# Near bias of an attention kernel: from 256 products of one head to 128 products of two heads, spread by GpSimd with masks

### What does this kernel compute?

```python
b, l, e = q.shape                                   # 1, 4096, 256
qkv = q @ in_proj_weight.T + in_proj_bias           # split into qh, kh, vh: 16 heads of 16
qh = qh / math.sqrt(d)
scores = jnp.einsum('bhid,bhjd->bhij', qh, kh)
rel = jnp.clip(pos[None, :] - pos[:, None], -K, K) + K            # K = 64
bias_r = jnp.einsum('bhid,rd->bhir', qh, rel_pe)                  # 129 rows of rel_pe
bias = jnp.take_along_axis(bias_r, rel, axis=-1)
attn = jax.nn.softmax(scores + bias, axis=-1)
out = jnp.einsum('bhij,bhjd->bhid', attn, vh)
```

### What was edited?

A slab's 256 offsets hold each query offset twice modulo 128. The kernel after makes one product for each of 128 residues u with a slice of a circular table, for two heads at once (64 columns), 8 products in each chunk. ScalarE copies them to circle, which holds the bias of both heads by query. POOL spreads circle into slabs: two multiplications with a mask of zeros and ones (band), one for each half of a slab, once to near_window in bf16 for the maxima and once to near_bias in f32 for the scores, which now holds two chunks and not two heads. The slices are relative to the last or the first row of rel_pe, whichever the keys hold, with the change now in the middle of the tile of the query's own keys: the score products change from one set of keys to the other at a cut half a tile earlier, and the first four products for the maxima of each chunk get one product more, of half_q (the second half of each tile of queries, copied by POOL) with 128 columns of the table. The bias runs 18 blocks ahead of the chunk and not 9, so the last 18 chunks have none of it, where the last 9 had none. VectorE no longer places the table, and its near_add takes its slab by constants and not by registers.

```diff
--- before.py
+++ after.py
@@ -44,14 +44,19 @@
 ROWS = TERMS * D
 MROWS = 2
 VW = D + 1
-WIN_TILES = TILES + TPC - 1
+WIN_TILES = TILES + TPC
 SLAB = 2 * P
 PAD = CLIP
 PAIRS = TILES // 2
 QUADS = TILES // 4
-BLOCK_U = SLAB // CHUNKS
+BLOCKS = 2 * CHUNKS
+BLOCK_U = P // BLOCKS
 BLOCK_W = BLOCK_U - 1 + P
 UG = BLOCK_U // 2
+CIRCLE = 2 * P - 1
 def project_heads(nc, x_T, w_in_T, b_in, pe_edges, rel_T, table, keys, q_parts, k_parts, v_wide):
...
@@ -246,19 +250,11 @@
             def cut_table():
                 dve.wait_ge(table_in, 16)
-                for start, width, first in ((0, PAD, 0), (PAD, 2 * CLIP - 1, 1), (PAD + 2 * CLIP - 1, P, 2 * CLIP),
-                                            (R_COLS, P, 0), (R_COLS + P, CLIP - 1, 1)):
-                    if first in (0, 2 * CLIP):
-                        src = table_raw[:, first:first + 1].to_broadcast([D, width])
-                    else:
-                        src = table_raw[:, first:first + width]
-                    ins = dve.tensor_copy(ext[:, start:start + width], src)
-                ins.then_inc(table_step, 1)
-                dve.wait_ge(table_step, 1)
-                dve.tensor_scalar(ext[:, 0:R_COLS], ext[:, 0:R_COLS], table_raw[:, 2 * CLIP:2 * CLIP + 1], None,
-                                  ALU.subtract)
-                dve.tensor_scalar(ext[:, R_COLS:], ext[:, R_COLS:], table_raw[:, 0:1], None,
-                                  ALU.subtract).then_inc(table_step, 1)
+                left, right = table_raw[:, 0:1], table_raw[:, 2 * CLIP:2 * CLIP + 1]
+                dve.tensor_scalar(ext[:, 0:P], table_raw[:, 1:P + 1], right, None, ALU.subtract)
+                dve.tensor_scalar(ext[:, P:CIRCLE], table_raw[:, 1:P], left, None, ALU.subtract)
+                dve.tensor_scalar(ext[:, CIRCLE:], left.to_broadcast([D, P]), right, None, ALU.subtract
+                                  ).then_inc(table_step, 2)
                 dve.wait_ge(table_step, 2)
                 dve.tensor_copy(ext_part[:, 0, :], ext[:]).then_inc(table_cut, 1)
                 dve.wait_ge(table_cut, 1)
...
@@ -349,14 +333,16 @@
         queries = [sb(f"queries{i}", [ROWS + MROWS, CH], BF16) for i in range(2)]
         max_queries = [sb(f"max_queries{i}", [ROWS, CH], BF16) for i in range(2)]
         values = [sb(f"values{i}", [P, TILES, VW]) for i in range(2)]
-        head_q = sb("head_q", [ROWS, 2, N + SLAB], BF16)
-        near_bias = sb("near_bias", [P, 2, TILES + 2, SLAB])
+        pair_q = sb("pair_q", [ROWS, 2, N], BF16)
+        circle = sb("circle", [P, 2, 2, N + 2 * PAD])
+        band = sb("band", [P, 2, P])
+        near_bias = sb("near_bias", [P, 2, TPC + 2, SLAB])
+        half_q = sb("half_q", [ROWS, 2, TPC, P], BF16)
         near_window = [sb(f"near_window{i}", [P, TPC + 2, SLAB + 2 * PAD], BF16) for i in range(2)]
-        block_q = [sb(f"block_q{i}", [ROWS, TILES, BLOCK_U], BF16) for i in range(2)]
+        block_q = [sb(f"block_q{i}", [ROWS, 2 * TILES, BLOCK_U], BF16) for i in range(2)]
         block_table = [sb(f"block_table{i}", [ROWS, BLOCK_W], BF16) for i in range(2)]
         probs = [sb(f"probs{i}", [P, 2, CH]) for i in range(4)]
         ident_b = sb("ident_b", [P, P], BF16)
-        one_f = sb("one_f", [P, 1, 1])
         one_b = sb("one_b", [ROWS, 1], BF16)
         out_sum = sb("out_sum", [P, TPC, VW])
         group_max = [sb(f"group_max{i}", [P, MAX_GROUPS]) for i in range(2)]
...
@@ -483,73 +471,94 @@
         @block.gpsimd
         def _(pool):
-            def load_head_q(h, par):
+            def load_pair_q(h):
                 for t, which in enumerate(Q_PARTS):
-                    pool.dma_start(head_q[t * D:(t + 1) * D, par, PAD:PAD + N],
-                                   q_parts[bass.ds(h, 1), which * D:(which + 1) * D, :]
-                                   ).then_inc(head_q_in[par], 16)
-            load_head_q(0, 0)
+                    pool.dma_start(pair_q[t * D:(t + 1) * D, :, :],
+                                   q_parts[bass.ds(h, 2), which * D:(which + 1) * D, :].rearrange("h d n -> d h n")
+                                   ).then_inc(pair_q_in, 16)
+            load_pair_q(0)
             for i in range(2):
                 pool.memset(near_window[i][:, :, 0:PAD], 0.0).then_inc(cleared, 1)
                 pool.memset(near_window[i][:, :, PAD + SLAB:], 0.0).then_inc(cleared, 1)
-                pool.memset(near_bias[:, i, 0, :], 0.0).then_inc(cleared, 1)
-                pool.memset(near_bias[:, i, TILES + 1, :], 0.0).then_inc(cleared, 1)
-            pool.memset(head_q[:, :, 0:PAD], 0.0).then_inc(cleared, 1)
-            pool.memset(head_q[:, :, PAD + N:], 0.0).then_inc(cleared, 1)
-            pool.memset(one_f[:], 1.0).then_inc(cleared, 1)
+                pool.memset(half_q[:, i, :, 0:P // 2], 0.0).then_inc(cleared, 1)
+            pool.memset(circle[:, :, :, 0:PAD], 0.0).then_inc(cleared, 1)
+            pool.memset(circle[:, :, :, PAD + N:], 0.0).then_inc(cleared, 1)
             pool.memset(one_b[:], 1.0).then_inc(cleared, 1)
             pool.wait_ge(cleared, CLEARED)
-            def copy_window(h, c, par):
-                n = h * CHUNKS + c
-                if c == 0:
-                    pool.wait_ge(bias_read, (h + 1) * (2 * CHUNKS))
+            def spread(out, gen, head, c, signal):
+                first, last = (1 if c == 0 else 0), (TPC + 1 if c == CHUNKS - 1 else TPC + 2)
+                for side in range(2):
+                    at = (TPC * c - 1 + first + side) * P
+                    src = circle[:, gen, head, at:at + (last - first) * P].rearrange("p g h (t u) -> p (g h t) u", u=P)
+                    ins = pool.tensor_tensor(out[:, first:last, side * P:(side + 1) * P], src,
+                                             band[:, side:side + 1, :].to_broadcast([P, last - first, P]), ALU.mult)
+                if first:
+                    ins = pool.memset(out[:, 0, :], 0.0)
+                if last == TPC + 1:
+                    ins = pool.memset(out[:, TPC + 1, :], 0.0)
+                ins.then_inc(signal, 1)
+            def make_window(n, gen, head, c):
+                if head == 0 and c == 0:
+                    pool.wait_ge(bias_read, (n // BLOCKS + 1) * (2 * BLOCKS))
                 pool.wait_ge(max_cut, n + 1)
-                same(pool, near_window[c % 2][:, :, PAD:PAD + SLAB],
-                     near_bias[:, par, TPC * c:TPC * c + TPC + 2, :], one_f).then_inc(window_ready, 1)
-            def copy_block(h, b, par):
-                e = h * CHUNKS + b
+                spread(near_window[c % 2][:, :, PAD:PAD + SLAB], gen, slice(head, head + 1), c, window_ready)
+                pool.wait_ge(max_queries_in[c % 2], (n // 2) * QUERY_DMAS + QUERY_DMAS)
+                same(pool, half_q[:, c % 2, :, P // 2:],
+                     max_queries[c % 2][:].rearrange("r (t q) -> r t q", q=P)[:, :, P // 2:], one_b
+                     ).then_inc(window_ready, 1)
+            def make_near(n, gen, head, c):
+                if not isinstance(n, int) or n >= 2:
+                    pool.wait_ge(near_added, (n - 1) * len(NEAR_PAIRS))
+                spread(near_bias[:, c % 2, :, :], gen, slice(head, head + 1), c, near_ready)
+            def copy_block(e, b):
                 if b == 0:
-                    pool.wait_ge(head_q_in[par], h // 2 * QUERY_DMAS + QUERY_DMAS)
+                    pool.wait_ge(pair_q_in, (e // BLOCKS) * QUERY_DMAS + QUERY_DMAS)
                 if not isinstance(e, int) or e >= 2:
                     pool.wait_ge(bias_ready, e * 2 - 2)
-                first = b * BLOCK_U
-                same(pool, block_table[b % 2][:], table[:, b, :], one_b)
-                src = head_q[:, par, first:first + N].rearrange("r (j u) -> r j u", u=P)
-                pool.tensor_copy(block_q[b % 2][:], src[:, :, 0:BLOCK_U]).then_inc(block_ready, 1)
-            for b in range(CHUNKS):
-                copy_block(0, b, 0)
-                if b == 3:
-                    load_head_q(1, 1)
-            copy_block(1, 0, 1)
-            copy_window(0, 0, 0)
-            copy_window(0, 1, 0)
-            copy_block(1, 1, 1)
-            def during(h, c, par, block, window):
-                later = (c + 2) // CHUNKS
-                if window:
-                    copy_window(h + later, (c + 2) % CHUNKS, (par + later) % 2)
+                first = P - 1 - (b * BLOCK_U + P // 2) % P - (BLOCK_U - 1)
+                same(pool, block_table[b % 2][:], table[:, first:first + BLOCK_W], one_b)
+                src = pair_q[:].rearrange("r h (j u) -> r (h j) u", u=P)
+                pool.tensor_copy(block_q[b % 2][:], src[:, :, b * BLOCK_U:(b + 1) * BLOCK_U]).then_inc(block_ready, 1)
+            def during(n, i, block):
+                gen, at = (i + 2) // BLOCKS % 2, (i + 2) % BLOCKS
+                make_window(n + 2, slice(gen, gen + 1), at // CHUNKS, at % CHUNKS)
+                make_near(n + 2, slice(gen, gen + 1), at // CHUNKS, at % CHUNKS)
                 if block:
```

(118 more changed lines are left out.)

### What did one profiled run look like?

One profiled execution on the slowest core, in us unless ns is written; L12 is line 12 of the kernel. 1 busy time (PEld: TensorE's weight loads), 2 busy tenths in 40 slices (PEclk: granted clock), 3 DMA queues, 4 the chain that ended last, 5 costly groups with the idle time before them and its releaser, 6 DMA issues. The chain is left out here.

```text
span 5090.4 us, 115530 instructions
## 1 busy us (share of the span) xinstructions
PE 4873.3 (96%) x33636; PEld 2498.8 (49%) x33636; DVE 4096.8 (80%) x8742; ACT 3113.8 (61%) x4636; POOL 1024.1 (20%) x828
## 2 busy tenths in 40 slices
PE   7799999999999999999999999999899989899899
PEld 4333333333333333333333333333688867688776
DVE  7588888888888888888888888897688844688755
ACT  5366666666666666666666666666666722566621
POOL 3311111111111111111111111110433310233210
PEclk8699999999999999999999999999899999999999
DMA  6422212122222221221212211122300000000000
GB/s 197 87 51 59 57 51 56 50 57 59 52 55 55 53 56 51 59 56 51 56 50 57 59 51 51 50 54 62 109 1 0 13 6 0 19 0 0 21 25 21
DMA packets 255914, 243.96 MB, mean 48 GB/s; under 512 B 86413, under 2 KB 199249, under 8 KB 253905
## 3 DMA queue, kind: packets, MB, share of 16 engines
q1 hardware_dynamic: 244592, 214.83, 16.1%
q0 software_dynamic: 8976, 26.77, 2.6%
q10 hardware_dynamic: 2256, 1.21, 0.1%
HBM read 210.72 MB, written 31.72 MB: 48 GB/s over the span
## 5 line engine op out<-in xcount | busy, mean ns | idle before, releaser
L840 DVE TENSOR_REDUCE group_max<-shared_ps 128x1 f32<-128x512 f32 x4048 | 2672.0, 686 | 388.7 <-PE shared_ps L588 316.6
L755 ACT ACTIVATE probs<-scores 128x1024 f32<-128x1024 f32 x2048 | 1986.8, 1022 | 985.5 <-DVE scores L815 707.1
L588 PE MATMUL shared_ps<-keys,max_queries 96*128 96x512 bf16 x4052 | 1406.8, 382 | 1.9 <-DVE group_max L840 1.0
L615 PE MATMUL scores<-queries,keys 98*128 98x512 bf16 (+3 forms) x4096 | 1224.5, 370 | 4.6 <-ACT probs L755 2.9
L630 PE MATMUL out_ps<-probs,values 128*17 128x512 f32 x8192 | 1078.9, 598 | 5.3 <-ACT probs L755 0.6
L588 PEld LDWEIGHTS shared_ps<-keys,max_queries 96*128 96x128 bf16 x4052 | 389.0, 96 | 1095.6 <-DVE group_max L840 599.4
L309 POOL TENSOR_TENSOR near_window<-near_bias,one_f 128x1536 bf16<-128x1536 f32 x128 | 351.6, 2747 | 2736.3 <-DVE max_parts L834 2127.8
L615 PEld LDWEIGHTS scores<-queries,keys 98*128 98x128 bf16 x4096 | 366.1, 98 | 304.6 <-ACT probs L755 60.6
L1608 ACT ACTIVATE sim_prob<-sim_prob,shift,norm 128x256 f32<-128x256 f32 x512 | 300.6, 591 | 23.7 <-DVE shift L1810 22.8
L641 PEld LDWEIGHTS shared_ps<-block_q,block_table 96*128 96x128 bf16 x4096 | 235.5, 114 | 106.5 <-issue 66.1
L641 PE MATMUL shared_ps<-block_q,block_table 96*128 96x32 bf16 x4096 | 274.6, 233 | 0.2
(11 more groups left out here) (206 smaller groups left out, 5700.8 us busy)
## 6 DMA issues: line engine op xcount, KB each, us to landing
keys<-k_parts SPq DMA_DIRECT2D x384, 96.0 KB, 2.1
values<-v_wide SPq DMA_DIRECT2D x448, 68.0 KB, 1.9
keys<-k_parts SPq DMA_DIRECT2D x384, 64.0 KB, 2.0
keys<-k_parts SPq DMA_DIRECT2D x128, 132.0 KB, 2.4
head_q<-q_parts POOLq DMA_DIRECT2D x96, 128.0 KB, 5.3
keys<-k_parts SPq DMA_DIRECT2D x384, 32.0 KB, 1.8
queries<-q_parts SPq DMA_DIRECT2D x768, 16.0 KB, 1.7
max_queries<-q_parts SPq DMA_DIRECT2D x762, 16.0 KB, 1.6
```

Of the source, the lines that this page charges most:

```text
L588: mm = pe.matmul(bank, max_queries[par][:, t * P:(t + 1) * P], keys[par][0:ROWS, (t + TPC * g) * P:(t + TPC * (g + 1)) * P], start=True, s ...
L615: mm = pe.matmul(out[:, 0:cut], keys[par][:, tile * P:(tile + 1) * P], queries[par][:, 0:cut], start=True, stop=True)
L755: act.activation(probs[s % 4][:], scores[s % 2][:], ACT.Exp).then_inc(exp_done, 1)
L840: dve.tensor_reduce(group_max[par][:, k:k + 1], bank, AX.X, ALU.max).then_inc(max_read, 1)
```

### What were the times without the change?

| what | value |
|---|---|
| median of 3 runs | 5094.32 us (5088.62 to 5097.21) |
| profiled execution, span | 5090.4 us |
| TensorE busy (PE) | 4873.3 us, 96% |
| VectorE busy (DVE) | 4096.8 us, 80% |
| ScalarE busy (ACT) | 3113.8 us, 61% |
| GpSimd busy (POOL) | 1024.1 us, 20% |
| products of the bias (L641) | 4096 with 32 columns, 274.6 us busy |
| copies of the bias by ScalarE (L746) | 256, 595 ns each |
| windows by POOL (L309, near_window) | 128, 2747 ns each |

### Did it help?

Run time stayed within half a per cent, up by 0.34%.

The changed kernel takes 5107.22 us (median of 6 runs, 5101.85 to 5110.75) where the kernel before takes 5090.31 us on the same chip (6 runs): a ratio of 1.0034, with a 95% interval of 1.0023 to 1.0046. It is 17 us slower; the forecast was 50 us faster.

What follows compares the result with a forecast made beforehand. TensorE and VectorE take turns at the limit in attention chunks. Savings of 48 us in 110 chunks and 7.5 us in nine, less 2 us in the last nine and 4 us at the start, give 5044 us (4993 to 5090).

Steps and rivals of the forecast that it cites:

- TensorE loses 2.14 us of bias products in a chunk, of which 1.08 us is on the path, and 0.64 us comes back: Attention chunks: bias products and additions change a chunk from 26.28 to 25.84 us, 0.44 us less in 110 chunks, 48 us.
- the 0.24 us for half_q and the extra score product: TensorE, each attention chunk: four half_q products cost their full 0.2 us; one more score product is put at 0.05 us.
- The bias products put back: TensorE, each chunk: 8 products of 64 columns, 0.55 to 0.65 us, costing 0.3 to 0.5 us of the path.
- POOL's work doubles but fits into a chunk and is due half a chunk later, so it is off the path: POOL in each chunk: twice its 4.5 us still fits, with its results due half a chunk later.
- The start costs 4 us: Ahead of the loop: POOL makes two windows and two slabs where it made two windows, 4 us more.
- The strongest way to the other side: POOL's chain is late for TensorE: Each chunk: POOL's longer chain (window, half_q, slab, block) costs 0.7 us, giving 5135 us; slower overall had chance 0.11.

### Why the forecast of 50 us less came out as 17 us more

The main cause: the work that was moved to POOL runs while VectorE makes two tiny instructions that can't run beside it. With POOL's slab for the scores made right after VectorE's last addition, the cut of 128 x 4 maxima took 1.46 us and not 0.16 us, and the second cut 0.40 and not 0.15 us; with POOL held back until the cuts were done, and nothing else changed, they took 0.16 and 0.15 us again and the kernel 5040.1 us instead of 5107.2 us (some 27 us of these 67 us came from the second cause, which was smaller in that run too). The second cause, nearly as large, is one burst of loads, 1.5 MB for two heads, in the place of two bursts of half its size, eight chunks apart: with these loads issued two parts at a time, the kernel took 5069.4 us. With both mended it took 5024.6 us.

The account, from the end of the first chunk to that of the last: 3316.7 us before, 3237.6 us with both losses taken away, which is what the rest of the change is worth (-79.1 us). Of that the waiting cuts take back 45.5 us (3283.1 us with the loads paced, 3237.6 us with the cuts freed as well) and the bursts 39.7 us (3322.8 us changed, 3283.1 us with paced loads): +6.1 us. Besides, the first chunk ends 13.4 us later, and the layers after the attention take 1536.5 us instead of 1541.1 us in these two executions (-4.6 us): 15 us, the difference of the two spans.

Point by point:

- *TensorE loses 2.14 us of bias products in a chunk, of which 1.08 us is on the path, and 0.64 us comes back.* Right in its mechanism, and too small. With both losses taken away a chunk with bias takes 25.57 and 25.72 us in turn, 0.64 us less than before; 0.44 us was forecast. The term that was mis-sized is the 0.24 us for half_q and the extra score product: chunks without bias, which hold just these additions, take 25.18 us once the cuts don't wait, against 25.20 us before. There they cost nothing; what they cost where bias products run too was not measured apart. The bias products put back cost 25.64 - 25.18 = 0.46 us, inside the 0.3 to 0.5 us forecast.
- *POOL's work doubles but fits into a chunk and is due half a chunk later, so it is off the path.* This is the step that failed. POOL was busy 8.7 us of a chunk (330.0 us in 1000 us), as forecast, and the waits from 1000 to 3000 us show none of TensorE for POOL. But the question was not only when POOL's results are due; it was what else runs while POOL works. In the kernel before, POOL began each chunk's work after VectorE's cuts, because its window waited for them. The new slab is released 2.2 us earlier, by the last addition, and lands on the cuts. The Trainium skill has the rule, in "SBUF — State Buffer", section "Who interferes with whom": VectorE and GpSimd share a pair of SBUF ports, whoever comes first holds it for a whole instruction, and a tensor_scalar in a two-port mode contends for it, as does an instruction with two SBUF inputs against one of GpSimd that reads SBUF, while a tensor_reduce doesn't. The trace agrees: the tensor_scalar ended with POOL's multiplication, the two-input second cut with POOL's copy, and a short tensor_reduce inside POOL's multiplication kept its 0.21 us. That the ports are what they wait for is the page's word; the runs show that they wait for POOL's instruction.
- *The loads are not in the sum at all.* This is the second step that failed, a term put at nothing: the diff shows two heads loaded at once, and it was given no price. At the first of the six bursts values took 11.9 us to land and max_queries 10.0 us (1.9 and 1.6 us as a median of the run); at each of the six TensorE waited 3.4 to 4.1 us for keys, and the chunk took 31 to 33 us. The six waits are 23.1 us of the 39.7 us. By estimate most of the rest is TensorE's clock: after the wait from 565.7 to 569.05 us it was granted 0.53 of full speed from 569 to 576 us, which is 3.3 us of work lost in those 7 us, and that chunk was 6.3 us longer than with paced loads (31.86 against 25.57 us). With paced loads, and before the change, the granted clock was 1.00 in that part of the kernel. Before, half as many bytes came at once, 5.3 us from issue to landing, and no chunk was longer than 26.4 us. The Trainium skill's "DMA: Bandwidth & Descriptors", section "Issuing engines are not separate DMA queues", has all loads run on the same DMA engines whichever engine issues them; the trace agrees, since loads issued by SP were slowed by those that POOL issued.
- *The start costs 4 us.* It cost 13.4 us in the profiled executions. TensorE's first product of the attention waited for keys until 163.4 us (159.7 us before), with two heads' queries being loaded in place of one's, and TensorE waited 6.4 us more for the blocks that POOL copies last. Copying them before the slabs moved the median by 1 us only, and POOL then waited 4.6 us for the second pair's load, which these blocks need. The other 3.3 us are not accounted for; TensorE's lower clock is part of the picture, as from 210 to 220 us it was granted 0.50 and before the change 1.00. How much of the 3.7 us is due to that load and how much to the scatter of executions is open: the first product began between 163.4 and 169.8 us in the changed kernel and the four edits of it, which all start with the same loads.
- *The strongest way to the other side: POOL's chain is late for TensorE.* The side was right and the way was not. POOL delayed VectorE, not by a result that came late but by its work itself, and TensorE waited for VectorE: 61.2 us in 76 chunks ahead of the products of the cut maxima.

### What carries over to other kernels?

Work given to an idle engine is not free because its result is due late: look up what the other engines run in that time, and place it by a wait where nothing that collides with it runs (one added wait was worth 45 us here). Loads merged into larger ones keep their bytes but not their peak; the loads that are due next pay for it, so issue them in parts. A wait of TensorE can cost more than its length: here 23.1 us of waiting for keys made the chunks 39.7 us longer, since the clock fell after each wait. An instruction that suddenly takes longer with the same shape is the quickest sign of both: compare shortest, median and longest of each line before looking for waits, since the stall inside these instructions counted as busy.

### What had not been expected of the hardware

An instruction of four elements on VectorE (0.16 us) stayed in the engine for 1.46 us because POOL's instruction was under way, and the profile counts this as busy time: VectorE's share rose from 87.6% to 91.3% in the stretch from 2000 to 3000 us without new work. POOL's multiplication by a mask took 1.81 us for 768 columns, more than half of the 2.75 us that it took for 1536 columns when the second operand was a single element, broadcast.
